# Four transformer layers on one core: layer 3 stores the output by groups of four tiles, and the sign network becomes one block

### What does this kernel compute?

```python
# layer 2 feed-forward: boolean kernels k0 (256x512), k1 (512x512), k2 (512x128)
def _conn_dense(kernel_bool, x):
    w = jnp.where(kernel_bool, 1.0, -1.0)
    return x @ w
h = jnp.concatenate([x, -x], axis=-1)
h = jax.nn.relu(s0 * _conn_dense(k0, h)) * 2
h = jax.nn.relu(s1 * _conn_dense(k1, h)) * 2
h = s2 * _conn_dense(k2, h)
...
# layer 3, the end of the program
x = _layernorm(x + _L3_ffn_ref(x, ...), axis=-1)   # experts' rows gathered, weighted, added to a shared expert
return x
```

### What does the change do?

The store of the output moves from a block of its own into the block of layer 3: SyncE waits for a count that ScalarE raises with each tile it writes, and stores every four tiles with a transfer of 256 KB. The block at the end of the program is gone. The sign network's two blocks become one; there is a semaphore for each of the three kernels' loads, the scales are loaded right behind `k0`, and VectorE unpacks `k0`, then `k1`, then `k2`, each with a semaphore that TensorE waits for where the matrix is first used.

```diff
@@ routed_layer, SyncE
                 for i in range(2):
                     sp.wait_ge(stored[i], 16 * len(range(i, NQ, 2)))
+                if cap2:
+                    for g in range(NG):
+                        sp.wait_ge(written, G * (g + 1))
+                        sp.dma_start(out[:, g * G:(g + 1) * G, :], x_state[:, g * G:(g + 1) * G, :]).then_inc(out_stored, 16)
+                    sp.wait_ge(out_stored, 16 * NG)
@@ routed_layer, ScalarE
-                        nc.scalar.activation(x_state[:, t, :], y[:, t, :], ACT.Identity, bias=..., scale=...)
+                        nc.scalar.activation(x_state[:, t, :], y[:, t, :], ACT.Identity, bias=..., scale=...).then_inc(written, 1)
@@ sign_mlp
-        loads = [k0, k1, k2, s0, s1, s2]                      # one semaphore
+        loads = [[k0, s0, s1, s2], [k1], [k2]]                # a semaphore each
...
             @block.vector
             def _(dve):
-                dve.wait_ge(loaded, 16 * len(loads))
-                w0a, w0b, w1, w2, scales                      # tensor_scalar each
-                dve.wait_ge(made, 5)
-                w0 = w0a - w0b
-        with nc.Block() as block:                             # second block begins
+                dve.wait_ge(loaded[0], 16 * len(loads[0]))
+                w0a, w0b, scales                              # tensor_scalar each
+                dve.wait_ge(made, 2)
+                w0 = w0a - w0b                                # made reaches 4
+                dve.wait_ge(loaded[1], 16)
+                w1                                            # raises made_w1
+                dve.wait_ge(loaded[2], 16)
+                w2                                            # raises made_w2
...
             def _(pe):
+                pe.wait_ge(made, 4)
                 with pe.Fori(0, NC // 2) as c2:
                     for parity in range(2):
                         # first matrix
+                        pe.wait_ge(made_w1, 1)
                         # second matrix
+                        pe.wait_ge(made_w2, 1)
                         # third matrix
@@ program
-        stored = nc.alloc_semaphore("out_stored")
-        with nc.Block() as block:
-            @block.sync
-            def _(sp):
-                sp.dma_start(d["out"].rearrange("(t p) c -> p t c", p=P), x_state[:]).then_inc(stored, 16)
-                sp.wait_ge(stored, 16)
```

More of the change, by code:

```diff
@@ L1646, in _, with routed_layer @@
                         norm_stats(b)
-def routed_layer(nc, layer, x_state, consts, w, dram, held, XT):
+def routed_layer(nc, layer, x_state, consts, w, dram, held, XT, out):
     name = f"L{layer}"
@@ L1769, in routed_layer @@
             hot, b1t_psum, b1t_out = sem("hot"), sem("b1t_psum"), sem("b1t_out")
+            written, out_stored = sem("written"), sem("out_stored")
             sh_psum, sh_out, sy_psum, sy_out = sem("sh_psum"), sem("sh_out"), sem("sy_psum"), sem("sy_out")
@@ L2066, in _ @@
                     for t in range(g * G, (g + 1) * G):
-                        nc.scalar.activation(x_state[:, t, :], y[:, t, :], ACT.Identity, bias=shift[:, t:t + 1], scale=rstd[:, t:t + 1])
+                        nc.scalar.activation(x_state[:, t, :], y[:, t, :], ACT.Identity, bias=shift[:, t:t + 1], scale=rstd[:, t:t + 1]).then_inc(written, 1)
             @block.vector
@@ L2377, in sign_mlp @@
         psY = [ctx.enter_context(nc.psum_tensor(f"{name}_Y{i}", [P, TC, P], F32)) for i in range(2)]
-        loaded, made = nc.alloc_semaphore(f"{name}_loaded"), nc.alloc_semaphore(f"{name}_made")
-        loads = [(k0[:], w["k0"].rearrange("(a p) f -> p a f", p=P)), (k1[:], w["k1"].rearrange("(a p) f -> p a f", p=P)),
-                 (k2[:], w["k2"].rearrange("(a p) f -> p a f", p=P))] + [(scales[:, i:i + 1], w[f"s{i}"].partition_broadcast(P)) for i in range(3)]
+        loaded = [nc.alloc_semaphore(f"{name}_loaded{i}") for i in range(3)]
+        made, made_w1, made_w2 = (nc.alloc_semaphore(f"{name}_{n}") for n in ("made", "made_w1", "made_w2"))
+        loads = [[(k0[:], w["k0"].rearrange("(a p) f -> p a f", p=P))] + [(scales[:, i:i + 1], w[f"s{i}"].partition_broadcast(P)) for i in range(3)],
+                 [(k1[:], w["k1"].rearrange("(a p) f -> p a f", p=P))], [(k2[:], w["k2"].rearrange("(a p) f -> p a f", p=P))]]
+        h_psum, h_out = Signal(nc, f"{name}_h_psum", 2 * NF), Signal(nc, f"{name}_h_out", 2 * NF)
+        y_psum, y_out = Signal(nc, f"{name}_y_psum", 1), Signal(nc, f"{name}_y_out", 1)
         with nc.Block() as block:
@@ L2383, in _ @@
             def _(sp):
[L2384 to L2389, removed]
-                dve.wait_ge(loaded, 16 * len(loads))
[L2392 to L2397, removed]
-                dve.wait_ge(made, 5)
-                nc.vector.tensor_tensor(w0[:], w0a[:], w0b[:], ALU.subtract).then_inc(made, 1)
-        h_psum, h_out = Signal(nc, f"{name}_h_psum", 2 * NF), Signal(nc, f"{name}_h_out", 2 * NF)
-        y_psum, y_out = Signal(nc, f"{name}_y_psum", 1), Signal(nc, f"{name}_y_out", 1)
-        with nc.Block() as block:
+                for part, signal in zip(loads, loaded):
+                    for dst, src in part:
+                        sp.dma_start(dst, src).then_inc(signal, 16)
+                for part, signal in zip(loads, loaded):
+                    sp.wait_ge(signal, 16 * len(part))
             @block.tensor
@@ L2430, in _ @@
                 h_out.open(act)
+                act.wait_ge(made, 4)
                 with act.Fori(0, NC // 2) as c2:
@@ L2443, in _ @@
                 y_out.open(dve)
+                dve.wait_ge(loaded[0], 16 * len(loads[0]))
+                nc.vector.tensor_scalar(w0a[:], k0[:, 0, :], 2.0, None, ALU.mult).then_inc(made, 1)
+                nc.vector.tensor_scalar(w0b[:], k0[:, 1, :], 2.0, None, ALU.mult).then_inc(made, 1)
+                nc.vector.tensor_scalar(scales[:, 0:2], scales[:, 0:2], 2.0, None, ALU.mult).then_inc(made, 1)
+                dve.wait_ge(made, 2)
+                nc.vector.tensor_tensor(w0[:], w0a[:], w0b[:], ALU.subtract).then_inc(made, 1)
+                dve.wait_ge(loaded[1], 16)
+                nc.vector.tensor_scalar(w1[:], k1[:], 2.0, -1.0, ALU.mult, ALU.add).then_inc(made_w1, 1)
+                dve.wait_ge(loaded[2], 16)
+                nc.vector.tensor_scalar(w2[:], k2[:], 2.0, -1.0, ALU.mult, ALU.add).then_inc(made_w2, 1)
                 with dve.Fori(0, NC // 2) as c2:
@@ L2513, in program @@
             elif step.startswith("ffn"):
-                routed_layer(nc, layer, x_state, consts, weights(f"f{layer}_"), dram, held, onward["XT"])
+                routed_layer(nc, layer, x_state, consts, weights(f"f{layer}_"), dram, held, onward["XT"], d["out"].rearrange("(t p) c -> p t c", p=P))
                 rows = TILES[layer] * P + (1 if layer == 0 else 0)
```

### Where does the old version spend its time?

How to read it: one execution, slowest core, us unless ns; L and a number is a source line. 1 busy time by engine, 2 the same in 40 slices (tenths; PEclk the granted TensorE clock), 3 DMA queues, 4 the chain that set the end, 5 groups by cost and what they waited for, 6 DMA issues and landing times. The chain is left out here.

```text
span 2745.3 us, 52198 instructions
## 1 busy us (share of the span) xinstructions
PE 2284.6 (83%) x17594; PEld 1597.8 (58%) x17594; DVE 1553.7 (57%) x4216; ACT 1545.5 (56%) x3740; POOL 1353.4 (49%) x2204
## 2 busy tenths in 40 slices
PE   6999999998385899996599679996996999965851
PEld 3666666666383566654599546653553677644740
DVE  3576676666414999996633357871002666432743
ACT  3666666665152999995355337874222576621421
POOL 2454554455326888852333267731002777536255
PEclk9999999999695999998699789998997999987975
DMA  4000000000412222211312143320001333021212
GB/s 153 1 1 1 2 1 1 1 1 1 125 59 80 82 77 73 66 42 33 119 47 51 34 124 117 113 75 8 0 0 58 108 97 96 28 67 63 87 56 63
DMA packets 105524, 151.83 MB, mean 55 GB/s; under 512 B 16995, under 2 KB 78325, under 8 KB 98229
## 3 DMA queue, kind: packets, MB, share of 16 engines
q1 hardware_dynamic: 92980, 125.71, 14.7%
q0 software_dynamic: 12288, 22.86, 3.3%
HBM read 100.39 MB, written 46.14 MB: 53 GB/s over the span
## 5 line engine op out<-in xcount | busy, mean ns | idle before, releaser
L181 POOL TENSOR_SCALAR A_prob<-A_prob,A_rinv 128x256 f32<-128x256 f32 x512 | 235.9, 479 | 343.2 <-DVE A_rinv L397 343.1
L993 DVE TENSOR_REDUCE A_nmax<-A_S 128x2 f32<-128x512 f32 (+1 forms) x512 | 312.0, 621 | 155.7 <-PE A_S L770 91.1
L922 ACT ACTIVATE A_PT<-A_E 128x512 f32<-128x512 f32 (+1 forms) x512 | 272.1, 549 | 124.2 <-PE A_E L788 47.6
L349 ACT ACTIVATE A_prob<-A_S,A_nmax 128x256 f32<-128x256 f32 x512 | 234.6, 476 | 4.9 <-DVE A_nmax L392 4.9
L392 DVE TENSOR_REDUCE A_nmax<-A_S 128x2 f32<-128x512 f32 x256 | 164.7, 685 | 94.3 <-PE A_S L268 94.3
L1830 POOL DMA_INDIRECT L_xe<-rows,L_index x112 | 106.5, 951 | 202.9 <-PE L_k L1917 88.2
L1588 DVE TENSOR_SCALAR_CACHE_REDUCE A_D<-A_S 128x256 f32<-128x256 f32 x512 | 193.4, 416 | 14.7 <-PE A_S L1371 14.5
L1594 DVE COPY A_PT<-A_T 128x512 f32<-128x512 f32 x256 | 174.9, 686 | 19.4 <-PE A_T L1384 19.2
L1384 PE MATMUL A_T<-ident_sb,A_D 128*128 128x128 f32 x1024 | 158.7, 278 | 28.3 <-ACT A_D L1513 15.0
L1948 PE MATMUL L_k<-L_w,L_hT 128*128 (+1 forms) x1184 | 163.8, 277 | 0.8 <-ACT L_hT L2058 0.7
L362 ACT ACTIVATE A_OT<-A_O,A_bv 128x256 f32<-128x256 f32 x128 | 60.6, 473 | 179.1 <-PE A_O L295 179.1
(11 more groups left out here) (392 smaller groups left out, 5935.2 us busy)
## 6 DMA issues: line engine op xcount, KB each, us to landing
A_QS<-stack_q SPq DMA_DIRECT2D x144, 192.0 KB
A_KS<-stack_k SPq DMA_DIRECT2D x144, 192.0 KB
results<-L_ye SPq DMA_DIRECT2D x46, 256.0 KB
stack_q<-A_parts SPq DMA_DIRECT2D x48, 192.0 KB
stack_k<-A_parts SPq DMA_DIRECT2D x48, 192.0 KB
L_w<-f_w SPq DMA_DIRECT2D x24, 256.0 KB, 11.3
sent<-A_zeros SPq DMA_DIRECT2D x9, 512.0 KB
L_xe<-sent SPq DMA_DIRECT2D x18, 256.0 KB
```

What stands on the lines that cost most here:

```text
L181: nc.gpsimd.tensor_scalar(prob[:, n % NP, j, t, :], prob[:, n % NP, j, t, :], rinv[:, n % NP, j, t:t + 1], 1.0, ALU.mult, ALU.mult).then_i ...
L349: nc.scalar.activation(prob[:, n % NP, j, t, :], psS[n % 2][j][:, t, :], ACT.Exp, bias=nmax[:, n % NP, j, t:t + 1], scale=1.0, accum_out=r ...
L922: nc.scalar.activation(PT[:, n % RING, :], psE[n % 2][:, 0:BLOCKS, :].rearrange("p a b -> p (a b)"), ACT.Exp, scale=scale).then_inc(expd, 1)
L993: nc.vector.tensor_reduce(nmax[:, b % 2, :, h], view, AX.X, ALU.max, negate=True).then_inc(maxed, 1)
```

### What were the times without the change?

| what | value |
|---|---|
| median of 3 runs | 2750.51 us (2749.47 to 2753.22) |
| profiled execution's own time | 2747.02 us |
| its span in the profile | 2745.3 us |
| TensorE busy | 2284.6 us (83%) |
| VectorE busy | 1553.7 us (57%) |
| ScalarE busy | 1545.5 us (56%) |
| GpSimd busy | 1353.4 us (49%) |
| mean granted TensorE clock, as a share of full speed | 0.912 |

### What was predicted before the run?

Both places were taken as bound by a serial chain, not any engine's throughput. 6.2 us at the end plus 3.3 us in the sign network, 9.5 us, turn 2750.5 into 2741.0 us, range 2736.5 to 2745.5.

### What happened to the run time?

About level: a run takes 0.44% less time than it did.

The changed kernel takes 2739.09 us, the median of six runs (2735.88 to 2741.66); the kernel before, run beside it, 2750.69 us (2747.96 to 2753.71). The ratio is 0.9956, with a 95% interval of 0.9944 to 0.9969: 11.6 us less. The forecast was 2741.0 us, 9.5 us less.

A forecast was written before the change was run, and what follows sets the result against it.

The forecast's parts named there:

- the 2 MB store, 8.7 us, is wholly exposed: Program's end: seven of eight stores leave during the tail; only the last, 256 KB, 2.9 us, remains; end 6.2 us earlier.
- The 4.2 us of block end, clearing and barrier are not saved: Program's end: the 4.2 us between ScalarE's last write and the store's issue stay, now behind the last store.
- loads for the first matrix land 1.0 us earlier: Sign network's start: loads 1.0 us earlier, unpacking of second and third matrices deferred 1.4, block boundary gone 0.9; together 3.3 us.
- no new wait arises: Sign network: second matrix, 1.22 us of unpacking, ready before TensorE finishes the first matrix of the first chunk.
- The strongest way to the other side: Tail: small stores sharing DMA engines delay eight gather groups 1.5 us each, 12 us in all, ending at 2753; held unlikely.

### Why was the prediction right, and where it was off?

The forecast was 9.5 us less, 6.2 at the end of the program and 3.3 in the sign network; 11.6 us less were measured. Direction and range held. The main cause is the store of the output: one transfer of 2 MB, 8.7 us, stood wholly behind ScalarE's last write, and of the eight transfers of 256 KB only the last is still behind it. From the last write to the end it is 4.15 instead of 13.27 us, 9.1 of the 11.6 us. With the store inside layer 3 alone the kernel took 0.9969 of its time (8.5 us less); with the sign network alone 0.9988 (3.3 us less).

- The step that the 2 MB store, 8.7 us, is wholly exposed, and that of the eight small ones only the last is left over: right. The small stores landed in 2.3 us in the median, beside the gathers and without slowing them. With a single transfer inside layer 3's block, the end came 10.0 us after the last write; with eight transfers 4.15 us after it.
- "The 4.2 us of block end, clearing and barrier are not saved: they now follow the last store": this step failed. It took a stretch between two events for the price of what the program does there. A block ends with a drain on each engine, an instruction behind which all engines meet. Only 1.0 us of the 4.2 was meeting, clearing and barrier. The other 3.2 us were the rest of GpSimd's drain, which is counted from GpSimd's last operation (the inverse root of the last variances, over at 2729.83 us) and not from ScalarE's last write (over at 2732.03): it ended at 2735.2. In all seven traces it ended 5.3 to 5.4 us after GpSimd's last operation, wherever the last write and the store lay, so after the change it runs beside the last store, and the two end within 0.2 us of each other. So the last store cost almost nothing instead of 2.9 us, and the tail gave 9.1 instead of 6.2 us. With GpSimd's last root left out (VectorE copies the variance into its place), in the kernel before and in the changed one, the drain was over before the last write, and the end came 10.1 and 4.0 us after that write: the store's move was then worth 6.1 us, close to the 6.2 of the forecast, in which the price of the block's end stands on both sides and drops out. In the kernel before the delay from last write to store fell from 4.2 to 1.09 us.
- The step that loads for the first matrix land 1.0 us earlier, 1.4 us of unpacking goes behind it and 0.9 us of block boundary goes: the sum, 3.3 us, came out as 3.45 at the sign network's first matmul, counted from the last write of its input XT. By terms, VectorE began 4.45 us after the first load's issue instead of 5.74 (1.3 gained), needed 1.5 us instead of 3.0 for the first matrix (1.6), and TensorE followed 0.4 us after it instead of 1.0 (0.6).
- The step that no new wait arises: right for the weights. But the clock was not thought of: in the profiled runs TensorE's granted clock stayed at its lower level (0.50) over 7 matmuls instead of 4, and by the first matmul of the second matrix 2.3 of the 3.45 us were left. So the forecast was 2.9 us short in the tail and in this pair of traces 1.0 us over in the sign network, and the two partly cancel in the sum. That the change keeps the clock low for longer is not shown: in traces of seven kernels, one each, the first eight matmuls took 5.47, 5.23 and 6.38 us in three kernels with the old network, and 6.61, 6.56, 6.36 and 5.22 us in four with the new one. From the last write of XT to the first matmul of the second matrix, the means are 20.8 us (20.2 to 21.6) and 17.9 us (16.9 to 18.3): about 2.9 us gained, with the clock's spread in both. The Trainium skill, "TensorE: Matmul & The Clock Gate", section "What's actually happening", says that the same kernel's count of slow matmuls differs from run to run; the spreads here, over kernels that share a network, agree.
- The strongest way to the other side, small stores holding back the gathers, did not happen. VectorE's last seven groups began 11.0 to 11.2 us apart before and after.

### What carries over to other kernels?

A gap between two events is split before it is priced: look at every engine's drain at the end of the block, and ask which one ended last and from which operation it is counted; what is counted from an early operation can run beside what is put behind a later one, as the last store did here. A final store is cut along the last stage's own groups, so that only the last group's transfer is left after the last write: here eight transfers ended 5.85 us earlier than one at the same place. Where GpSimd's drain ends a block last, taking GpSimd's last operation away brings the end forward by as much as the drain outlasts the others: 3.2 us in the kernel before, and 0.15 us in the changed one, where the last store ends nearly as late. What the root would cost on another engine no run shows; here it was replaced by a copy that does not compute it.

### What did the runs show of the hardware?

In this kernel GpSimd's drain at the end of a block was long where GpSimd had issued transfers in it, and its end followed GpSimd's last operation. At the end of layer 3 it ended 5.3 to 5.4 us after that operation, whether the operation was over 7 us after the last gather (the root of the last group) or directly behind it (the root of the group before, where the last one was taken away). In other blocks of the kernel before it ended 4.3 and 6.6 us after the last operation (the routed layers 0 and 1, which end in gathers), 6.6 us (layer 2's attention, with gathers and small direct transfers), 2.7 us (layer 1's attention, with gathers) and 1.4 us (layer 3's attention, with small direct transfers only); in layer 0's attention, where GpSimd issues no transfer, it was 0.1 us. What the drain waits for, no run here shows. It is also what holds up the start of the sign network, before and after the change: layer 2's attention writes XT last at 1893.56 us, all other engines' drains are over by 1893.7, GpSimd's ends at 1898.1, and the first load goes out at 1899.09, 5.53 us after XT in both kernels. The change left that wait as it was.

A store from SyncE of 256 KB landed in 2.3 us in the median (2.3 to 2.7) and one of 2048 KB in 8.7 us, so the larger costs 6.4 us for 1792 KB more; an estimate from these two sizes leaves about 1.4 us for size zero. The Trainium skill, "DMA: Bandwidth & Descriptors", section "Anatomy of one DMA — SWDGE (gpsimd) path", has a fit for transfers issued from GpSimd, 2.0 us plus the bytes at 436 GB/s. An estimate by that page's fit would be 2.6 and 6.8 us. These stores were issued from SyncE, which that fit does not cover, and the traces differ from it, most for the large store; the measured times decide here.
